# A two-layer graph network on one core: the first normalisation on ScalarE, input loads on SyncE's queue, and a new order for every engine

## The chip, the core and the metric

The kernel runs on one core of a Trainium2 chip. Its engines work side by side and meet only by semaphores: TensorE (PE, matrix products), VectorE (DVE), ScalarE (ACT), GpSimd (POOL), and SyncE (SP), which here only issues transfers; ACT can issue transfers too. The metric is the device time of one execution in microseconds (us); the less the better.

## The reference

For each of 32 graphs there are a matrix x (256 nodes by 256 features) and a weighted adjacency matrix adj (256 x 256). Two layers follow, each with a residual and a normalisation of the rows:

```python
# layer 0
y = x @ w ; s = y @ a
A = tanh((s[:, None] + s[None, :]) / 8) * 8
A = where(A >= 0, A, 0.1 * A)
A = exp(A) * adj
A = A / sum(A, -1) * sum(adj, -1)
x = layernorm(x + A @ x @ w)
# layer 1
Xw = x @ Wv + bv ; sj = Xw @ aw[:d] ; si = Xw @ aw[d:]
alpha = adj * exp(leaky_relu(sj[None, :] + si[:, None] + ab, 0.2))
transition = alpha / (sum(alpha, -1) + 1e-12)
H = sum over k = 0, 1, 2 of (transition^k @ x) @ Wk[k] + bk[k]
x = layernorm(x + relu(H))
```

layernorm subtracts the mean of a row and divides by sqrt(variance + 1e-5).

## The kernel before

The work is cut by graph. A graph's 256 nodes lie on 128 partitions, two to each (T = 2), so a matrix is a tile of 128 x 512 numbers of fp32. Every step of a graph is a small function, and each engine has a list of such steps, written out by hand: a `straight` part for the start, a `steady` loop of 3 blocks of 8 graphs (24 graphs), and a `straight` part for the tail. In `steady` the number beside a step says how many graphs back it works: `(turn, 3)` in the round of graph g turns graph g - 3. An engine follows its list in order; a step that waits holds all that stand behind it.

The steps of a graph, in order of need. PE `embed` computes y = x @ w and the column s into the PSUM tile pY. DVE `s0_column` takes s; SP `send_s0` and `spread_s0` write it to memory and read it back as a row on all partitions (s_row, s_all). ACT `tanh` (tile E0), DVE `leaky0`, ACT `exp_0`, POOL `times_adj0` (L614) make the attention matrix; ACT `keep_y` moves y out of PSUM and `sum_adj` sums the rows of adj. PE `attend0` (L318) multiplies, into pY again. DVE `residual0` (L717 to L728) forms h = x + r * (A @ y) in X1 and signals h_ready, which is also what frees pY. DVE `stats0` and `moments0` give mean and variance, POOL `std0` (L603, L605) gives 1 / sqrt(variance + eps), and DVE `norm0` (L768) normalises X1 in place:

```python
last = nc.vector.tensor_scalar(X1[:, g.place, t, :], X1[:, g.place, t, :], mv0[:, g.slot, t, 0:1],
                               rstd0[:, g.slot, t:t + 1], ALU.subtract, ALU.mult)
```

PE `turn` (L328) transposes X1 into pT; ACT `high` (L521) and DVE `low` (L785) split it into two fp16 parts; PE `weights2`, `weights1`, `weights0` (L338) multiply by the three weight matrices into pX, p1 and p0. DVE `s1_columns`, SP `send_s1` and `spread_s1`, ACT `z`, DVE `leaky1`, ACT `exp_1`, POOL `times_adj1` (L618) make the second attention matrix E1; ACT `keep_G` and `keep_V1`, DVE `keep_V0` empty the PSUM tiles. PE `hop1` (L365), DVE `add_V1` (L753 to L762), PE `hop2` (L375), DVE `residual1`, `relu_add` and `stats1`, POOL `std1`, DVE `shift` (L821), ACT `finish` (L537) and `store` end it. `finish` does the second normalisation as scale and bias of one ACT instruction, with the bias -mean * rstd that `shift` makes.

In the start and the tail, where there is no time for the way through memory, PE spreads s by a product with ones (`spread_s0`, `spread_s1`, L383, L392). Before anything else DVE prepares constants: `products_sj` and `products_si` need the weights wv, aw, bv and ab; `largest_entries` needs W; POOL's `sum_bias` (L596, L598) needs bk_all, and its result is first used by `keep_V0`. While the first input is under way PE multiplies tiles of ones (`stay_warm`).

PE's steady round is `weights1` 5, `embed` 0, `turn` 3, `hop1` 5, `attend0` 2, `weights2` 3, `hop2` 5, `weights0` 3. SP loads the inputs of graphs 0 to 3; ACT issues the 28 others of each of the four kinds (xT_in, x_in, adj_in, adj_rows), between its own steps. SP's steady round has the sends and spreads alone.

## Time and profile before

| | |
|---|---|
| median of 3 runs | 415.51 us (415.18 to 415.59) |
| the profiled execution's own time | 415.27 us |
| its span, first to last instruction | 413.3 us |
| granted TensorE clock, mean | 0.992 of full |
| busy: PE, DVE, ACT, POOL | 386.0, 334.8, 227.2, 159.9 us |
| DMA queue q10 (ACT's) | 39.72 MB |
| DMA queue q1 (SP's) | 11.73 MB |

The profile's page gives busy times and groups of instructions by line; the waits tell for whom an engine stood idle; the timeline lists an engine's instructions in order, with the idle time ahead of each in brackets. Matmuls overlap, so a duration in the timeline is longer than the distance to the next start, and the distance between starts is what a step costs. Small idle times on an engine that others wait for add up; on one for which nobody waits they don't matter.

### The profile page before, as it was taken

What the parts mean: (1) busy time and instruction counts of PE and PEld (TensorE: products, weight loads), DVE (VectorE), ACT (ScalarE), POOL (GpSimd) and SP (SyncE); (2) the same over time, 40 slices, a digit from 0 to 9 for tenths busy, and PEclk for the clock granted to TensorE, in tenths of its full rate; (3) what the DMA queues carried; (4) which work ended last, traced back from release to release, by engine and by line L of the source; (5) the groups of instructions that cost most, each with busy time, mean ns of one, the idle gap of its engine ahead of it and who ended that gap; (6) DMA issues with size and microseconds to landing.
All of it is one profiled execution on the core that took longest, in us unless ns stands there. A gap on an engine that the chain in (4) does not pass through costs nothing.

```text
span 413.3 us, 7802 instructions
## 1 busy us (share of the span) xinstructions
PE 386.0 (93%) x2383; PEld 327.4 (79%) x2383; DVE 334.8 (81%) x1013; ACT 227.2 (55%) x517; POOL 159.9 (39%) x205
## 2 busy tenths in 40 slices
PE   8578999999999999999999999999999999999882
PEld 8467888888888888888888888888888888888771
DVE  0849888888888888888888888888888878968984
ACT  1545565556565655655565556565655565447334
POOL 0232244443334444433344434334444433523431
PEclk9989999999999999999999999999999999999998
DMA  6955356764567445573465554672558642101012
GB/s 212 387 201 117 71 86 145 146 130 153 147 100 112 143 140 152 130 149 126 95 125 147 142 148 131 152 112 95 143 137 137 149 143 26 40 14 39 17 62 102
DMA packets 40948, 51.70 MB, mean 125 GB/s; under 512 B 11616, under 2 KB 20192, under 8 KB 40928
## 3 DMA queue, kind: packets, MB, share of 16 engines
q10 hardware_dynamic: 22512, 39.72, 38.3%
q1 hardware_dynamic: 18416, 11.73, 11.9%
q8 instruction: 10, 0.16, 0.2%
q14 instruction: 10, 0.08, 0.1%
HBM read 42.99 MB, written 8.44 MB: 124 GB/s over the span
## 4 chain that ended last, share of the span: by engine, by line
PE 47%; DVE 22%; POOL 18%; ACT 5%; issue 4%; DMA 3%; ACTq 1%; POOLq 0%; DVEq 0%
PE pX L365 13%; PE pY L318 12%; DVE X L768 11%; PE pX L338 8%; POOL E L614 7%; POOL rstd L605 6%; PE pT L328 5%; PE pU L375 4%; DVE E L775 4%; POOL var L603 4%; ACT E L490 3%; DMA bk_all<-in_bk 3%; PE p L338 3%; DVE X L725 2%; PE pY L306 1%
## 5 line engine op out<-in xcount | busy, mean ns | idle before, releaser
L614 POOL TENSOR_TENSOR E<-E,adj_in 128x512 f32<-128x512 f32 x32 | 41.7, 1304 | 141.1 <-ACT E L490 141.1
L338 PE MATMUL p<-Wh,XT 128*128 128x256 f16 x512 | 90.4, 272 | 0.4 <-issue 0.4
L338 PE MATMUL p<-Wl,XT 128*128 128x256 f16 x256 | 69.5, 271 | 0.0
L318 PE MATMUL pY<-y,E 128*128 128x257 f32 x248 | 60.7, 388 | 4.8 <-POOL E L614 4.7
L365 PE MATMUL pX<-G,E 128*128 128x257 f32 x256 | 61.4, 382 | 2.4 <-DVE U L759 1.1
L375 PE MATMUL pU<-U,E 128*128 128x256 f32 x256 | 60.8, 380 | 0.1
L768 DVE TENSOR_SCALAR X<-X,mv,rstd 128x256 f32<-128x256 f32 x64 | 48.9, 803 | 14.8 <-POOL rstd L605 14.6
L318 PEld LDWEIGHTS pY<-y,E 128*128 128x128 f32 x248 | 49.2, 200 | 11.2 <-POOL E L614 5.3
L306 PE MATMUL pY<-w_a,xT_in 128*128 128x257 f32 x240 | 57.4, 381 | 0.2 <-DMA xT_in<-in_xT 0.2
L338 PEld LDWEIGHTS p<-Wh,XT 128*128 128x128 f16 x512 | 49.4, 96 | 7.5 <-issue 0.8
L605 POOL TENSOR_TENSOR rstd<-var,minus_half 128x2 f32<-128x2 f32 x64 | 53.1, 830 | 5.0
L365 PEld LDWEIGHTS pX<-G,E 128*128 128x128 f32 x256 | 47.8, 196 | 7.9 <-issue 2.2
L375 PEld LDWEIGHTS pU<-U,E 128*128 128x128 f32 x256 | 48.0, 196 | 4.5 <-DVE U L759 0.3
L618 POOL TENSOR_TENSOR E<-E,adj_in 128x512 f32<-128x512 f32 x32 | 41.3, 1290 | 22.9 <-ACT E L517 22.9
L306 PEld LDWEIGHTS pY<-w_a,xT_in 128*128 128x128 f32 x240 | 44.6, 196 | 4.5 <-issue 0.3
L521 ACT ACTIVATE XT<-pT 128x512 f16<-128x512 f32 x32 | 19.1, 596 | 52.1 <-PE pT L328 52.1
L338 PE MATMUL pX<-Wh,XT 128*128 128x258 f16 x256 | 47.4, 273 | 0.1
L603 POOL TENSOR_TENSOR var<-mv,eps 128x2 f32<-128x2 f32 x64 | 22.7, 355 | 63.2 <-DVE mv L747 62.8
L490 ACT ACTIVATE E<-E 128x512 f32<-128x512 f32 x32 | 20.2, 630 | 47.6 <-DVE E L775 47.6
L537 ACT ACTIVATE res<-H,shift,rstd 128x256 f32<-128x256 f32 x64 | 34.8, 592 | 16.8 <-DVE shift L821 16.3
L517 ACT ACTIVATE E<-E 128x512 f32<-128x512 f32 x32 | 20.2, 630 | 34.2 <-DVE E L780 34.1
L338 PE MATMUL pX<-Wl,XT 128*128 128x258 f16 x128 | 34.9, 272 | 0.0
(94 smaller groups left out, 611.8 us busy)
## 6 DMA issues: line engine op xcount, KB each, us to landing
result<-res ACTq DMA_DIRECT2D x32, 256.0 KB, 4.4
xT_in<-in_xT ACTq DMA_DIRECT2D x28, 256.0 KB, 4.9
adj_in<-in_adjT ACTq DMA_DIRECT2D x28, 256.0 KB, 4.9
adj_rows<-in_adj ACTq DMA_DIRECT2D x28, 256.0 KB, 3.8
x_in<-in_x ACTq DMA_DIRECT2D x28, 256.0 KB, 4.6
s_all<-s_row SPq DMA_DIRECT2D x55, 128.0 KB, 4.0
xT_in<-in_xT SPq DMA_DIRECT2D x4, 256.0 KB, 7.9
adj_rows<-in_adj SPq DMA_DIRECT2D x4, 256.0 KB, 11.7
```

What stands on the lines that cost most here:

```text
L306: last = nc.tensor.matmul(bank[:, t, 0:D + 1], xT_in[:, g.slot, c, t:N:T], w_a[:, c, :], start=(c == 0), stop=(c == C - 1))
L318: last = nc.tensor.matmul(bank[:, t, 0:D + 1], E0[:, g.slot, j, t:N:T], y[:, g.slot, j, :], start=(j == 0), stop=(j == T - 1))
L338: last = nc.tensor.matmul(bank[:, t, 0:hi - lo], XT[:, g.half, xp, c, t, :], wp[:, c, lo:hi], start=(n == 0), stop=(n == 3 * C - 1))
L365: last = nc.tensor.matmul(pX[:, t, 0:D + 1], E1[:, g.slot, j, t:N:T], G[:, g.slot, j, :], start=(j == 0), stop=(j == T - 1))
L375: last = nc.tensor.matmul(pU[:, t, :], E1[:, g.slot, j, t:N:T], U[:, g.slot, j, :], start=(j == 0), stop=(j == T - 1))
L490: nc.scalar.activation(E0[:, g.slot], E0[:, g.slot], ACT.Exp, scale=8.0).then_inc(exp0, 1)
L537: last = nc.scalar.activation(res[:, g.slot, t, :], H[:, g.slot, t, :], ACT.Identity, bias=shift1[:, g.slot, t:t + 1], scale=rstd1[:, g.sl ...
L603: nc.gpsimd.tensor_tensor(var[:, g.slot], mv[:, g.slot, :, 1], eps[:, :], ALU.add).then_inc(var_ready, 1)
L605: nc.gpsimd.tensor_tensor(rstd[:, g.slot], var[:, g.slot], minus_half[:, :], ALU.pow)\
L614: nc.gpsimd.tensor_tensor(E0[:, g.slot], E0[:, g.slot], adj_in[:, g.place], ALU.mult).then_inc(E0_ready, 1)
L618: nc.gpsimd.tensor_tensor(E1[:, g.slot], E1[:, g.slot], adj_in[:, g.place], ALU.mult).then_inc(E1_ready, 1)
L768: last = nc.vector.tensor_scalar(X1[:, g.place, t, :], X1[:, g.place, t, :], mv0[:, g.slot, t, 0:1], rstd0[:, g.slot, t:t + 1], ALU.subtra ...
```

## The change

ACT does `norm0` now, as scale and bias; DVE makes the bias in a small step `shift0`. `relu_add` waits for `X1_ready`, since X1 is written by another engine. All loads are issued by SP. Every list is new, and the steady loop begins at graph 7 in place of 6. In it, `embed` waits for h_ready of 2 graphs back in place of 3, and `sum_bias` stands behind three of POOL's products. The diff, cut to its core:

```diff
-FIRST = 6
+FIRST = 7
@@ SP
-            straight(((xT_first, 0), (xT_first, 1), (rows_first, 0), (adj_first, 0), (xT_first, 2), (x_first, 0),
-                      (xT_first, 3), (rows_first, 1), (adj_first, 1), (x_first, 1), (rows_first, 2), (adj_first, 2),
-                      (x_first, 2), (rows_first, 3), (adj_first, 3), (x_first, 3), (send_s0, 4), (spread_s0, 4),
-                      (send_s0, 5), (send_s1, 2)))
-            steady(sp, ((spread_s0, 1), (send_s0, 0), (spread_s1, 4), (send_s1, 3)))
+            straight(((next_xT, 0), (next_xT, 1), (next_rows, 0), (next_adj, 0), (next_xT, 2), (next_x, 0),
+                      (next_xT, 3), (next_rows, 1), (next_adj, 1), (next_x, 1), (next_rows, 2), (next_adj, 2),
+                      (next_x, 2), (next_rows, 3), (next_adj, 3), (next_x, 3), (next_xT, 4), (next_adj, 4),
+                      (next_rows, 4), (next_xT, 5), (next_xT, 6), (next_adj, 5), (next_adj, 6), (send_s0, 4),
+                      (spread_s0, 4), (next_x, 4), (next_rows, 5), (send_s0, 5), (next_xT, 7), (send_s1, 2),
+                      (next_x, 5), (next_rows, 6), (spread_s0, 5), (next_x, 6), (send_s0, 6)))
+            steady(sp, ((next_x, 0), (spread_s1, 5), (spread_s0, 1), (send_s1, 4), (next_rows, 0), (next_xT, -1),
+                        (next_adj, 0), (send_s0, 0)))
@@ PE
-            def embed(g, bank_sem=h_ready, ahead=-3):
+            def embed(g, bank_sem=h_ready, ahead=-2):
-            def attend0(g, bank_sem=y_kept, ahead=2):
+            def attend0(g, bank_sem=y_kept, ahead=1):
-            def weights2(g, bank_sem=U_ready, ahead=-2):
+            def weights2(g, bank_sem=U_ready, ahead=-3):
-            def hop1(g, bank_sem=G_kept, ahead=1):
+            def hop1(g, bank_sem=G_kept, ahead=2):
...
-            straight(((embed, 0, None), (embed, 1, None), (spread_s0, 0, None), (embed, 2, y_kept, -2),
-                      (spread_s0, 1, None), (embed, 3, y_kept, -2), (attend0, 0), (turn_top, None),
...
+            straight(((embed, 0, None), (embed, 1, None), (spread_s0, 0, None), (spread_s0, 1, None),
+                      (attend0, 0, y_kept, 0), (attend0, 1, y_kept, 0), (embed, 2), (spread_s0, 2, None),
+                      (turn_top, 0, None), (spread_top, 0, top_scaled, 0), (embed, 3), (turn, 0, up_ready, 0),
+                      (attend0, 2, y_kept, 0), (spread_s0, 3, tanh0, -3), (need_W2, None), (weights2, 0, y_kept, 3),
...
-            steady(pe, ((weights1, 5), (embed, 0), (turn, 3), (hop1, 5), (attend0, 2), (weights2, 3), (hop2, 5),
-                        (weights0, 3)))
+            steady(pe, ((weights1, 4), (attend0, 2), (hop1, 6), (turn, 3), (embed, 0), (hop2, 6), (weights0, 4),
+                        (weights2, 3)))
...
-                      (weights1, -1), (spread_s1, -1, h_ready, 0), (weights0, -2), (hop2, -2), (hop1, -1, G_kept, 0),
+                      (weights0, -2), (spread_s1, -1, z1, -1), (hop2, -2), (weights1, -1), (hop1, -1, G_kept, 0),
                       (weights0, -1), (hop2, -1)), B)
@@ ACT
+            def norm0(g):
+                done(act, shift0_ready, g)
+                for t in range(T):
+                    last = nc.scalar.activation(X1[:, g.place, t, :], X1[:, g.place, t, :], ACT.Identity,
+                                                bias=minus_mean0[:, g.slot, t:t + 1], scale=rstd0[:, g.slot, t:t + 1])
+                last.then_inc(X1_ready, 1)
...
-            steady(act, ((exp_1, 5), (keep_G, 4), (keep_V1, 5), (next_rows, -2), (high, 3), (keep_y, 0), (finish, 6),
-                         (sum_adj, -1), (tanh, 1), (next_adj, -2), (store, 6), (next_x, -1), (next_xT, -2),
-                         (exp_0, 1), (z, 4)))
+            steady(act, ((z, 5), (high, 3), (sum_adj, 1), (exp_1, 5), (tanh, 1), (keep_V1, 4), (exp_0, 1), (store, 7),
+                         (keep_y, 0), (keep_G, 3), (norm0, 2), (finish, 6)))
@@ POOL
-            straight(((sum_bias, None), (times_adj0, 0), (times_adj0, 1), (std0, 0), (times_adj0, 2), (std0, 1),
-                      (std0, 2), (times_adj1, 0), (times_adj0, 3), (times_adj0, 4)))
-            steady(pool, ((std0, 3), (times_adj1, 5), (std1, 6), (times_adj0, 1)))
+            straight(((times_adj0, 0), (times_adj0, 1), (std0, 0), (std0, 1), (times_adj0, 2), (sum_bias, None),
+                      (times_adj0, 3), (std0, 2), (times_adj1, 0), (std0, 3), (times_adj0, 4), (times_adj1, 1),
+                      (std0, 4)))
+            steady(pool, ((times_adj0, 2), (std1, 7), (times_adj1, 5), (std0, 2)))
@@ DVE
-            def norm0(g):
+            def shift0(g):
                 done(dve, rstd0_ready, g)
...
+                nc.vector.scalar_tensor_tensor(out=minus_mean0[:, g.slot], in0=mv0[:, g.slot, :, 0], scalar=-1.0,
+                                               in1=rstd0[:, g.slot], op0=ALU.mult, op1=ALU.mult)\
+                    .then_inc(shift0_ready, 1)
...
+                done(dve, X1_ready, g)
...
-            steady(dve, ((s1_columns, 4), (leaky0, 2), (stats0, 3), (residual1, 6), (moments0, 3), (leaky1, 5),
-                         (relu_add, 6), (norm0, 3), (stats1, 6), (moments1, 6), (s0_column, 0), (keep_V0, 4),
-                         (shift, 6), (low, 3), (add_V1, 5), (residual0, 2)))
+            steady(dve, ((low, 4), (moments0, 3), (leaky0, 2), (residual1, 7), (shift0, 3), (relu_add, 7),
+                         (stats1, 7), (s1_columns, 4), (moments1, 7), (keep_V0, 5), (shift, 7), (residual0, 2),
+                         (add_V1, 6), (leaky1, 5), (s0_column, 0), (stats0, 2)))
```

The parts of the lists for start and tail that are left out are rearranged in the same manner; each step of each graph stands in them once, as before.

## Rows read from the trace of the kernel before

**Rows 1.** The page, its first lines: span and busy time of each engine.

```profile
span 413.3 us, 7802 instructions
...
PE 386.0 (93%) x2383; PEld 327.4 (79%) x2383; DVE 334.8 (81%) x1013; ACT 227.2 (55%) x517; POOL 159.9 (39%) x205
```

**Rows 2.** Waits of PE: line, waited for whom: us in total, times, longest.

```profile
PE pT L328 <- DVE X L768: 7.7, 26, 0.8
PE pY L318 <- POOL E L614: 4.7, 2, 4.3
```

**Rows 3.** Timeline of PE, one steady graph: start, duration, line, operation, idle before.

```profile
199.89 0.66 PE L328 MATMUL pT<-identity,X 128*128 128x128 f32 x4 [0.32 <-DVE X L768]
200.38 1.91 PE L365 MATMUL pX<-G,E 128*128 128x257 f32 x8
202.13 1.90 PE L318 MATMUL pY<-y,E 128*128 128x257 f32 x8
...
209.62 1.91 PE L306 MATMUL pY<-w_a,xT_in 128*128 128x257 f32 x8
...
211.76 0.66 PE L328 MATMUL pT<-identity,X 128*128 128x128 f32 x4 [0.23 <-DVE X L768]
```

**Rows 4.** Timeline of PE in the tail, a `turn` that doesn't wait.

```profile
372.59 0.60 PE L328 MATMUL pT<-identity,X 128*128 128x128 f32 x4
```

**Rows 5.** Timeline of DVE and POOL beside rows 3, and DVE later.

```profile
202.54 0.15 DVE L753 TENSOR_SCALAR den<-pX 128x2 f32<-128x2 f32 x1
...
202.92 0.88 DVE L759 SCALAR_TENSOR_TENSOR U<-pX,r,V 128x256 f32<-128x256 f32 x2
...
204.06 0.17 DVE L717 RECIPROCAL inv<-pY 128x2 f32<-128x2 f32 x1 [0.26 <-PE pY L318]
...
204.58 0.88 DVE L725 SCALAR_TENSOR_TENSOR X<-pY,r,x_in 128x256 f32<-128x256 f32 x2
...
210.03 1.67 DVE L768 TENSOR_SCALAR X<-X,mv,rstd 128x256 f32<-128x256 f32 x2 [0.58 <-POOL rstd L605]
...
209.96 1.27 POOL L618 TENSOR_TENSOR E<-E,adj_in 128x512 f32<-128x512 f32 x1
...
351.79 0.73 DVE L768 TENSOR_SCALAR X<-X,mv,rstd 128x256 f32<-128x256 f32 x2
```

**Rows 6.** Groups by line: busy us, mean ns of one, idle before.

```profile
L768 DVE TENSOR_SCALAR X<-X,mv,rstd 128x256 f32<-128x256 f32 x64 | 48.9, 803 | 14.8 <-POOL rstd L605 14.6
...
L537 ACT ACTIVATE res<-H,shift,rstd 128x256 f32<-128x256 f32 x64 | 34.8, 592 | 16.8 <-DVE shift L821 16.3 <-ACT res L537 0.5
...
L821 DVE SCALAR_TENSOR_TENSOR shift<-mv,rstd 128x2 f32<-128x2 f32 x32 | 5.0, 158 | 10.1 <-POOL rstd L605 10.1
```

**Rows 7.** Timeline of DVE, ACT, POOL and PE in the start.

```profile
10.72 0.43 DVE L650 CUSTOM_DVE_ANT_0 product<-wv,aw_all 128x256 f32<-128x256 f32 x1 [4.08 <-DMA ab_all<-in_ab]
...
14.96 0.63 ACT L490 ACTIVATE E<-E 128x512 f32<-128x512 f32 x1 [0.27 <-DVE E L775]
...
18.24 0.73 POOL L596 TENSOR_TENSOR b_sum<-bk_all 128x256 f32<-128x256 f32 x1 [16.46 <-DMA bk_all<-in_bk]
...
19.79 1.71 POOL L614 TENSOR_TENSOR E<-E,adj_in 128x512 f32<-128x512 f32 x1
...
21.55 3.48 PE L318 MATMUL pY<-y,E 128*128 128x257 f32 x8 [4.29 <-POOL E L614]
```

**Rows 8.** Busy time by stretch: length, each engine (instructions), granted clock, DMA, GB/s.

```profile
20.00:25.00 5.00, 3.45 (x10) 2.73 (x11) 0.38 (x1) 1.91 (x6) 2.73 (x2) 0.66 1.05 387
```

**Rows 9.** DMA issues to landing: whole span, then those at 3.42 and 6.16.

```profile
s_all<-s_row SPq DMA_DIRECT2D x55, 128.0 KB, 4.0
...
s_row<-s SPq DMA_DIRECT2D x55, 1.0 KB, 4.3
...
adj_in<-in_adjT SPq DMA_DIRECT2D x1, 256.0 KB, 8.2
...
adj_in<-in_adjT SPq DMA_DIRECT2D x1, 256.0 KB, 11.2
```

More of the change, by code:

```diff
@@ L256, in _, with next_xT, next_x, next_adj @@
             sp.dma_start(w_a[:, :, 0:D], w.rearrange("(p c) o -> p c o", c=C)).then_inc(ld_w, 16)
-            def xT_first(g):
+            def next_xT(g):
                 load_xT(sp, g)
-            def x_first(g):
+            def next_x(g):
                 load_x(sp, g)
-            def adj_first(g):
+            def next_adj(g):
                 load_adj(sp, g)
-            def rows_first(g):
+            def next_rows(g):
                 load_rows(sp, g)
@@ L394, in spread_s1, with turn_top, spread_top @@
                 last.then_inc(row1_spread, 1)
-            def turn_top():
+            def turn_top(g, bank_sem, ahead=0):
+                freed(pe, g, bank_sem, ahead)
                 pe.wait_ge(top_ready, 1)
                 nc.tensor.transpose(pT[0:K + 1, 0, 0, :], top[:, :], identity32[:, :]).then_inc(top_turned, 1)
-            def spread_top():
+            def spread_top(g, bank_sem, ahead=0):
+                freed(pe, g, bank_sem, ahead)
                 pe.wait_ge(top_scaled, 1)
@@ L424, in _ @@
             pe.wait_ge(wa_ready, 1)
-            straight(((embed, 0, None), (embed, 1, None), (spread_s0, 0, None), (embed, 2, y_kept, -2),
-                      (spread_s0, 1, None), (embed, 3, y_kept, -2), (attend0, 0), (turn_top, None),
-                      (spread_s0, 2, None), (spread_top, None), (embed, 4, h_ready, -4), (attend0, 1),
-                      (spread_s0, 3, tanh0, -3), (need_scales, None), (turn, 0, None), (attend0, 2), (need_W10, None),
-                      (weights1, 0, tanh0, 1), (need_W2, None), (weights2, 0, h_ready, 1), (weights0, 0, tanh0, 3),
-                      (turn, 1), (spread_s1, 0, tanh0, 2), (embed, 5), (weights2, 1, G_kept, -1), (weights0, 1),
-                      (turn, 2), (hop1, 0), (spread_s1, 1, z1, -1), (attend0, 3), (weights2, 2), (hop2, 0, z1, 1),
-                      (weights0, 2)))
@@ new lines, in _ @@
+            steady(pe, ((weights1, 4), (attend0, 2), (hop1, 6), (turn, 3), (embed, 0), (hop2, 6), (weights0, 4),
+                        (weights2, 3)))
+            straight(((weights1, -5), (attend0, -3), (turn, -4), (hop1, -7), (weights0, -5), (embed, -1),
+                      (weights2, -4), (hop2, -7), (turn, -3), (hop1, -6), (weights0, -4), (attend0, -2),
+                      (weights2, -3), (hop2, -6), (weights1, -4), (hop1, -5), (weights1, -3), (turn, -2),
+                      (spread_s1, -3, h_ready, 1), (hop2, -5), (weights2, -2), (attend0, -1, z1, -2), (hop1, -4),
+                      (weights1, -2), (spread_s1, -2, h_ready, 1), (weights0, -3), (hop1, -3, U_ready, -1),
+                      (hop2, -4), (turn, -1), (hop1, -2, U_ready, -1), (hop2, -3), (weights2, -1, U_ready, -1),
+                      (weights0, -2), (spread_s1, -1, z1, -1), (hop2, -2), (weights1, -1), (hop1, -1, G_kept, 0),
@@ new lines, in _ @@
+            steady(act, ((z, 5), (high, 3), (sum_adj, 1), (exp_1, 5), (tanh, 1), (keep_V1, 4), (exp_0, 1), (store, 7),
+                         (keep_y, 0), (keep_G, 3), (norm0, 2), (finish, 6)))
+            straight(((high, -4), (z, -6), (tanh, -2), (exp_1, -6), (norm0, -3), (keep_G, -4), (high, -3),
+                      (exp_0, -2), (keep_y, -1), (z, -5), (sum_adj, -2), (exp_1, -5), (keep_V1, -5), (sum_adj, -1),
+                      (keep_G, -3), (keep_V1, -4), (norm0, -2), (tanh, -1), (z, -4), (high, -2), (exp_0, -1),
+                      (z_spread, -3), (exp_1, -4), (keep_V1, -3), (keep_G, -2), (exp_1, -3), (store, -8),
+                      (finish, -7), (z_spread, -2), (exp_1, -2), (norm0, -1), (store, -7), (keep_V1, -2), (high, -1),
+                      (finish, -6), (store, -6), (z_spread, -1), (keep_G, -1), (exp_1, -1), (finish, -5), (store, -5),
+                      (keep_V1, -1), (finish, -4), (finish, -3), (store, -4), (store, -3), (finish, -2), (store, -2),
@@ L762, in add_V1 @@
                 last.then_inc(U_ready, 1)
-            def norm0(g):
+            def shift0(g):
                 done(dve, rstd0_ready, g)
-                for t in range(T):
-                    last = nc.vector.tensor_scalar(X1[:, g.place, t, :], X1[:, g.place, t, :], mv0[:, g.slot, t, 0:1],
-                                                   rstd0[:, g.slot, t:t + 1], ALU.subtract, ALU.mult)
-                last.then_inc(X1_ready, 1)
+                nc.vector.scalar_tensor_tensor(out=minus_mean0[:, g.slot], in0=mv0[:, g.slot, :, 0], scalar=-1.0,
+                                               in1=rstd0[:, g.slot], op0=ALU.mult, op1=ALU.mult)\
+                    .then_inc(shift0_ready, 1)
             def leaky0(g):
```

111 lines of the change are left out of this document (46 added, 65 removed).

## The prediction, made before the change was run

> **What bounds the kernel now.** I read the page's busy line first, then the waits of PE, then the timeline of one graph, then the start. PE is busy for 386.0 of 413.3 us [rows 1], so the time is PE's work plus the stretches in which PE gets nothing. PE's work is not changed in amount, and it runs in a fixed order; therefore I only count what PE loses, before and after. The list of waits has two large items: the transposes of `turn` wait for DVE's first normalisation, 7.7 us in 26 waits, and `attend0` of graph 0 waits 4.3 us for POOL [rows 2].
>
> In the steady loop (24 graphs) a graph takes 211.76 - 199.89 = 11.87 us. A step of eight fp32 products takes 202.13 - 200.38 = 1.75. `embed` starts at 209.62, so its issue is over at 211.37, and `turn` begins only at 211.76: 0.39 lost [rows 3]. `turn` itself lasts 0.66 after that wait and 0.60 where it doesn't wait [rows 3, 4], so a graph loses 0.39 + 0.06 = 0.45, and PE's own pace is 11.42 us. What `turn` waits for is L768: two instructions that begin at 210.03, as soon as POOL has given rstd, and last 1.67 together [rows 5].
>
> Over the whole run: from the first `embed` (about 7.5) to the last `hop2` PE has 32 x 11.42, less that last step's 1.75, plus 9 row spreads of some 0.44 and two tiny products, some 368 us. The trace has 396 there, so 28 are lost, and 24 x 0.45 = 10.8 of them in the steady loop. I put 12 into the start (up to the `turn` of graph 3 near 57) and the rest, some 5, into the tail.
>
> **Part 1: the normalisation goes to ScalarE.** DVE loses 64 instructions, 48.9 us, mean 803 ns, and gets 32 small ones (`shift0`, the form of L821, 158 ns, 5.0 us in all): 334.8 - 48.9 + 5.0 = 291 us. ACT gets 64 of the form of L537, 592 ns each by its group: 227.2 + 37.9 = 265 us, 64% of the span [rows 1, 6]. Neither is a bound by amount. The cost in latency is about nothing: 0.16 for shift0 and at most 2 x 0.59 for norm0 in place of 1.67 [rows 5, 6]. What counts is the order. In the new PE loop, `attend0` of a graph is followed by hop1, turn, embed, hop2, weights0, weights2, weights1, attend0, hop1, and then by its own `turn`: 11.42 + 1.75 = 13.2 us from the end of `attend0` to `turn`. The chain in between (residual0 1.4, statistics and moments about 1, POOL's pair 0.9 to 1.6, shift0, norm0 1.1) needs some 6. ACT comes to norm0 after keep_G, which must wait for weights2 and DVE's s1 columns; I place it some 1.8 us ahead of `turn`. So the 0.45 goes.
>
> A row shows why L768 was so slow: 1.67 us for two beside POOL's product with adj, which runs from 209.96 for 1.27, and 0.73 for two where POOL is idle [rows 5]. The Trainium skill, page "SBUF — State Buffer", section "SBUF: two separate sides", says that VectorE in a two-port mode and GpSimd take one port pair by an exclusive lock, and that ScalarE has its own; the rows agree. By that rule alone norm0 on ACT never stretches, and the time would be that of my forecast.
>
> What is late next? The new order puts `embed` behind hop1 and turn of the same round and lets it wait for residual0 of the graph whose `attend0` has just filled pY (h_ready, 2 back in place of 3). Between them lie 1.75 + 0.44 = 2.19 us. residual0 begins 0.18 after the last product's issue (202.13 + 1.75 = 203.88, against 204.06) and ends at 205.46: 1.58 us [rows 3, 5]. 0.61 to spare, if DVE is free at that moment. The same holds for `hop2`, which follows hop1 by turn and embed, 2.19 us; add_V1 takes 202.54 to 203.80 = 1.26, plus 0.18: 0.75 to spare [rows 5]. DVE has 291/334.8 of its old load, some 9 of 11.4 us, and my walk through its list by the old durations brings it to residual0 about half a microsecond ahead of need. So I leave 0.05 per graph for collisions: between 0 and 0.45 is possible. Gain: 24 x 0.40 = 9.6, and at most 10.8.
>
> **Part 2: the start.** POOL's list began with sum_bias, which waited for bk_all till 18.24; the first product with adj began at 19.79 though ACT had begun exp_0 at 14.96, and PE began `attend0` at 21.55 after 4.29 idle. That idle PE then ran the step in 3.48 rather than 1.75: the granted clock between 20 and 25 is 0.66, between the two levels, 2.4 and 1.2 GHz [rows 7, 8]. In the change sum_bias stands behind three products, and embeds 2 and 3 behind `attend0` of graphs 0 and 1. Walk: DVE still waits for the constants till 10.72 [rows 7], so PE's second row spread is at 12.6 as before; exp_0 of graph 0 ends near 14; adj of graph 0 has landed at 3.42 + 8.2 = 11.6; so `attend0` of graph 0 is at 15.4, PE idle for 2.3. adj of graph 1 lands at 6.16 + 11.2 = 17.4 [rows 9], its product ends at 18.7, PE idle 1.6 more. embed 2 follows at 20.5, embed 3 near 25, `turn` of graph 0 near 27.5, and from there I find every operand ready in time. PE reaches the first steady round at 57.8 with 42.6 us of work done since 7.5: 7.7 lost. The clock: before it fell after 4.3 idle; here the idle is 4.9 in three pieces, so I charge the same 1.7 once (bounds 0 and 3.5, for one or two `attend0` at half clock). Start: 12 - 7.7 - 1.7 = 2.7 gained, between 0.9 and 4.3.
>
> **Part 3: loads on SP's queue.** 112 loads leave ACT's queue. They were issued beside ACT's work and no PE wait of [rows 2]'s size came from them; ACT is no bound by amount, so I give nothing for that. In the new SP list two loads and the two spreads alternate, and three loads stand ahead of send_s0, each waiting for old events (a slot freed four graphs ago). A small transfer takes 4.3 and a spread 4.0 [rows 9]. From the end of `embed` to the `attend0` of the same graph lie 2 x 11.42 - 5.7 = 17.1 us in the new order; 8.3 for the transfers and about 4 for column, tanh, leaky, exp and product leave 4.8 spare. So nothing, as long as the transfers aren't held up.
>
> **Part 4: the tail.** The last six steps of PE are the same kind with the same cover (spread of s1, then 1.75 and 1.31 of work, then hop1 of the last graph). I take 0, bounds 2 either way.
>
> **Sum**, against the profiled execution's own 415.27 (413.3 of span and 2.0 around it; the median of the runs is 415.51, 0.2 more): 415.5 - 9.6 - 2.7 - 0 = 403.2 us. The floor of the terms is 415.5 - 10.8 - 4.3 - 2 = 398.4.
>
> **Rivals.**
> (A) A new wait takes the place of `turn`'s. pY has one buffer, and DVE's list has shift, which waits for POOL, ahead of residual0: where POOL's rstd comes 0.5 late, embed and hop2 are late. Against it: the walk above; for it: spare times of 0.6 that a walk by mean durations can't promise in each round, and POOL's collisions with DVE's two-input operations. If half the stall comes back: 24 x 0.22 = 5.4, 408.4; all of it: 24 x 0.45 less the 1.2 already left, 412.8.
> (B) The start gives nothing: idle in three pieces costs the clock twice, or adj of graph 1 comes later. 415.5 - 9.6 - 0 = 405.9.
> (C) Slower: small transfers behind loads. In the old kernel sends and spreads had q1 for themselves after the start, and 256 KB loads had q10. adj of graph 1 lands 5.8 us after that of graph 0 with four others between, 1.16 each [rows 9]; three loads ahead of both small transfers add 7.0, the chain from embed to attend0 is 15.3 + 4 = 19.3, and the period (19.3 + 5.7) / 2 = 12.5. That gives 415.5 + 24 x (12.5 - 11.87) - 2.7 = 427.9. It decides from the point where the two together take 14.3 in place of 8.3 (a period of 11.98). Against it: the sender's operand, s0, is ready some 5 us after the loads ahead of it were issued, and the spread is behind only one load.
> The Trainium skill, page "DMA: Bandwidth & Descriptors", section "Queues, rings and completion order", says that an engine consumes a ring's descriptors in order and goes round-robin between queue rows by the packet. That speaks for (C), since small transfers lose their own row; no row here shows small transfers behind loads on one queue in the steady loop.
>
> **Chances.** Forecast 0.60, (A) 0.20 (half and all alike), (B) 0.12, (C) 0.08. The time is the forecast's, 403.2. Its own range is 399 to 406. The range for 8 in 10 runs from 398.4, all terms at their best, to 411, which takes in (B) and the milder half of (A); what lies above is (C) and the rest of (A), and a little lies below. 0.2% is 0.8 us, about what a measurement of this kernel can tell from no change. Forecast, (A) and (B) are all faster by more than that: 0.92, less 0.04 for cases between (A) and (C), which gives faster 0.88, same 0.04, slower 0.08.
>
> **What would show it.** Part 1: PE's wait at `turn` for the normalisation near zero, and 11.4 to 11.5 us from turn to turn. (A): a PE wait at L306 or L375 for DVE. Part 2: `attend0` of graph 0 near 15.4 and of graph 1 near 18.7, and the granted clock around them. Part 3: s_row and s_all landing in about 4 us; (C) shows 7 or more and ACT's tanh waiting for s_all. The prediction fails if ACT, in list order, holds `high` or keep_G back for finish or z, which I excluded only by a walk in which it has 0.9 us to spare.

## The result, and the profile after

The changed kernel takes 397.26 us (median; 396.20 to 398.54), the kernel before 415.35 in the same comparison: a ratio of 0.9567 (95% interval 0.9537 to 0.9597). I had said 403.2, with a range from 398.4 to 411, so the time lies below the range. The profiled execution took 397.21. Of two kernels below, one execution each ran in a slower state of the chip, and their figures leave it out.

The page of the changed kernel, beside [rows 1], with two kinds of the DMA issues beside [rows 9]:

```profile
span 395.4 us, 7875 instructions
...
PE 379.3 (96%) x2383; PEld 333.9 (84%) x2383; DVE 322.0 (81%) x981; ACT 260.3 (66%) x581; POOL 152.2 (38%) x205
...
q14 instruction: 11, 0.09, 0.1%
...
s_all<-s_row SPq DMA_DIRECT2D x55, 128.0 KB, 5.0
s_row<-s SPq DMA_DIRECT2D x55, 1.0 KB, 4.4
```

The waits of PE, beside [rows 2] (line, waited for whom: us in total, times, longest):

```profile
PE pY L323 <- POOL E L613: 2.7, 1, 2.7
...
PE pX L370 <- POOL E L617: 1.0, 1, 1.0
...
PE pT L333 <- ACT X L485: 0.6, 2, 0.4
```

The 26 waits of `turn` have become two, and `attend0` of graph 0 waits 2.7 in place of 4.3. Nothing of their size has come in. The timeline of PE in a steady graph, beside [rows 3]:

```profile
199.73 1.90 PE L370 MATMUL pX<-G,E 128*128 128x257 f32 x8
201.47 0.60 PE L333 MATMUL pT<-identity,X 128*128 128x128 f32 x4
201.90 1.91 PE L311 MATMUL pY<-w_a,xT_in 128*128 128x257 f32 x8
203.65 1.89 PE L380 MATMUL pU<-U,E 128*128 128x256 f32 x8
205.37 0.27 PE L343 MATMUL p<-Wh,XT 128*128 128x256 f16 x1
...
209.31 1.91 PE L323 MATMUL pY<-y,E 128*128 128x257 f32 x8
211.06 1.90 PE L370 MATMUL pX<-G,E 128*128 128x257 f32 x8
```

From hop1 to hop1 it is 211.06 - 199.73 = 11.33 us, and each step begins where the last one's issue ends: 1.74 + 0.43 + 1.75 + 1.72 + 3.94 + 1.75 = 11.33. So PE loses nothing in this graph, and 11.33 is its own pace, the sum of its steps. The other engines beside it (timeline of DVE, ACT and POOL):

```profile
200.33 0.88 DVE L725 SCALAR_TENSOR_TENSOR X<-pY,r,x_in 128x256 f32<-128x256 f32 x2
...
206.96 1.21 DVE L767 SCALAR_TENSOR_TENSOR minus_mean<-mv,rstd 128x2 f32<-128x2 f32 x1
...
210.29 1.08 ACT L485 ACTIVATE X<-X,minus_mean,rstd 128x256 f32<-128x256 f32 x2
...
206.88 1.26 POOL L613 TENSOR_TENSOR E<-E,adj_in 128x512 f32<-128x512 f32 x1
```

residual0 ends at 201.21, 0.7 ahead of `embed` at 201.90. norm0 ends at 211.37, 1.4 ahead of the next `turn` at 212.80. The start (timeline of PE; then busy time by stretch, with the granted clock third from the right, ahead of the DMA share and GB/s):

```profile
8.36 1.91 PE L311 MATMUL pY<-w_a,xT_in 128*128 128x257 f32 x8
...
16.25 3.23 PE L323 MATMUL pY<-y,E 128*128 128x257 f32 x8 [2.70 <-POOL E L613]
19.28 2.41 PE L323 MATMUL pX<-y,E 128*128 128x257 f32 x8
```

```profile
15.00:20.00 5.00, 3.75 (x10) 3.07 (x11) 3.54 (x10) 3.58 (x15) 2.47 (x2) 0.69 1.05 389
20.00:25.00 5.00, 4.23 (x20) 3.20 (x19) 4.21 (x16) 0.66 (x2) 0.54 (x2) 0.97 0.93 317
```

**Where the time went.** At 11.33 per graph PE's work from the first `embed` to the start of the last `hop2` is 32 x 11.33 - 1.75 + 9 x 0.44 + 0.4 = 365.2. The span divides into PE's lead-in, this work, what PE loses, and the end after the last hop2. I count the start up to the `turn` of graph 3, the loop as the 24 periods from there to the `turn` of graph 27, and the tail from there on. These two turns, before and after:

```profile
57.17 0.65 PE L328 MATMUL pT<-identity,X 128*128 128x128 f32 x4 [0.30 <-DVE X L768]
...
342.82 0.66 PE L328 MATMUL pT<-identity,X 128*128 128x128 f32 x4 [0.55 <-DVE X L768]
```

```profile
53.15 0.60 PE L333 MATMUL pT<-identity,X 128*128 128x128 f32 x4
...
326.13 0.60 PE L333 MATMUL pT<-identity,X 128*128 128x128 f32 x4
```

| us | before | after | gained |
|---|---|---|---|
| lead-in, to the first `embed` | 7.48 | 8.36 | -0.88 |
| lost in the start | 12.1 | 9.0 | 3.1 |
| lost in the 24 periods of the loop | 13.7 | 1.06 | 12.6 |
| lost in the tail | 5.15 | 2.2 | 2.95 |
| PE's work | 365.2 | 365.2 | 0 |
| from the last `hop2` to the end | 9.67 | 9.58 | 0.1 |
| span | 413.3 | 395.4 | 17.9 |

Before, the 24 periods are 11.90 each in the mean, 0.57 over 11.33. PE's steps up to the `turn` of graph 3, added at the lengths they have where nothing waits, are 37.6 us before and 35.8 after, of 49.69 and 44.79. After, the 24 periods are 272.98 us together where 24 x 11.33 is 271.92, and nearly all of the 1.06 lies in the first of them, which lasts 12.32; the others are 11.33 or 11.34. In the tail, the waits of PE before name two that are gone or smaller after:

```profile
PE pX L365 <- DVE U L759: 1.1, 1, 1.1
PE pX L365 <- POOL E L618: 1.1, 1, 1.1
```

The first, a hop1 that waited for add_V1, has no counterpart in the new tail. The second, the last hop1, still waits for POOL's product, 1.0 us. The rest of the tail's gain is several waits of at most half a microsecond each, among them `attend0` for POOL (0.39) and a spread of s1 (0.34).

The lead-in is no work of the change: its 40 warming products took 7.30 us here, 6.10 before, and between 6.43 and 7.61 in the kernels below, none of which touched them.

### The profile page after: what moved, and what is told of

The parts are those of the page before. It is cut to its first block, busy times and chain, and to the rows that moved or that the text cites. A ratio compares the mean times of both kernels' runs of the same rounds, so it can differ in the third digit from the quotient of the medians.

```text
span 395.4 us, 7875 instructions
## 1 busy us (share of the span) xinstructions
PE 379.3 (96%) x2383; PEld 333.9 (84%) x2383; DVE 322.0 (81%) x981; ACT 260.3 (66%) x581; POOL 152.2 (38%) x205
## 4 chain that ended last, share of the span: by engine, by line
PE 82%; DVE 9%; ACT 2%; issue 2%; POOL 2%; DMA 2%; SPq 0%; POOLq 0%; DVEq 0%
PE p L343 18%; PE pY L311 13%; PE pX L370 12%; PE pY L323 12%; PE pU L380 11%; PE pX L343 10%; PE pT L333 3%; PE pU L426 2%; DMA s_all<-s_row 2%; DVE H L808 1%; DVE bn L739 1%; DVE E L774 1%; DVE E L779 1%; DVE H L799 1%; ACT E L477 1%
## 5 line engine op out<-in xcount | busy, mean ns | idle before, releaser
L343 PE MATMUL p<-Wh,XT 128*128 128x256 f16 x512 | 94.1, 272 | 0.0
L530 ACT ACTIVATE G<-pX,down 128x512 f32<-128x512 f32 x32 | 22.0, 688 | 60.7 <-DVE s L832 60.7
L370 PEld LDWEIGHTS pX<-G,E 128*128 128x128 f32 x256 | 49.5, 196 | 7.0 <-POOL E L617 1.3
L380 PEld LDWEIGHTS pU<-U,E 128*128 128x128 f32 x256 | 49.6, 196 | 5.4 <-DVE U L759 0.3
L323 PEld LDWEIGHTS pY<-y,E 128*128 128x128 f32 x248 | 46.8, 199 | 7.8 <-POOL E L613 2.9
L602 POOL TENSOR_TENSOR var<-mv,eps 128x2 f32<-128x2 f32 x64 | 24.6, 385 | 72.5 <-DVE mv L747 72.5
L604 POOL TENSOR_TENSOR rstd<-var,minus_half 128x2 f32<-128x2 f32 x64 | 44.2, 691 | 5.0
L485 ACT ACTIVATE X<-X,minus_mean,rstd 128x256 f32<-128x256 f32 x64 | 34.6, 590 | 1.7 <-DVE minus_mean L767 1.7
L767 DVE SCALAR_TENSOR_TENSOR minus_mean<-mv,rstd 128x2 f32<-128x2 f32 x32 | 32.2, 1006 | 3.2 <-POOL rstd L604 1.5
L491 ACT ACTIVATE E<-E 128x512 f32<-128x512 f32 x32 | 20.1, 630 | 17.2 <-DVE E L774 17.2
```

Source lines behind the costliest of these rows:

```text
L323: last = nc.tensor.matmul(bank[:, t, 0:D + 1], E0[:, g.slot, j, t:N:T], y[:, g.slot, j, :], start=(j == 0), stop=(j == T - 1))
L343: last = nc.tensor.matmul(bank[:, t, 0:hi - lo], XT[:, g.half, xp, c, t, :], wp[:, c, lo:hi], start=(n == 0), stop=(n == 3 * C - 1))
L370: last = nc.tensor.matmul(pX[:, t, 0:D + 1], E1[:, g.slot, j, t:N:T], G[:, g.slot, j, :], start=(j == 0), stop=(j == T - 1))
L380: last = nc.tensor.matmul(pU[:, t, :], E1[:, g.slot, j, t:N:T], U[:, g.slot, j, :], start=(j == 0), stop=(j == T - 1))
L485: last = nc.scalar.activation(X1[:, g.place, t, :], X1[:, g.place, t, :], ACT.Identity, bias=minus_mean0[:, g.slot, t:t + 1], scale=rstd0[ ...
L602: nc.gpsimd.tensor_tensor(var[:, g.slot], mv[:, g.slot, :, 1], eps[:, :], ALU.add).then_inc(var_ready, 1)
```

## The experiments

Three questions: is it ScalarE, or the order of the lists, that frees `turn` (the first three kernels); what the start is worth and through what (the next three); and how near a new wait is (rival (A)), which the kernels that slow DVE ask. Two try a price that the new order and the new queue might have, and the last takes by itself the wait that I had not seen in the loop.

**The changed kernel with norm0 back on DVE, in shift0's place.**

```diff
-                nc.vector.scalar_tensor_tensor(out=minus_mean0[:, g.slot], in0=mv0[:, g.slot, :, 0], scalar=-1.0,
-                                               in1=rstd0[:, g.slot], op0=ALU.mult, op1=ALU.mult)\
-                    .then_inc(shift0_ready, 1)
+                for t in range(T):
+                    last = nc.vector.tensor_scalar(X1[:, g.place, t, :], X1[:, g.place, t, :], mv0[:, g.slot, t, 0:1],
+                                                   rstd0[:, g.slot, t:t + 1], ALU.subtract, ALU.mult)
+                last.then_inc(X1_ready, 1)
...
-                         (keep_y, 0), (keep_G, 3), (norm0, 2), (finish, 6)))
+                         (keep_y, 0), (keep_G, 3), (finish, 6)))
```

> The changed kernel with all its new lists, but the first normalisation is done by VectorE again, at the place where shift0 stood. Theory 'order': the wait at turn went because the new lists leave some 13 us between attend0 and turn; the engine matters little. In the changed kernel shift0 takes 1.0 us in the mean on VectorE (a tiny step stretched beside GpSimd's product), so two instructions of 0.4 to 1.35 in its place cost 0.5 more per graph, and VectorE had about 0.6 to spare ahead of residual0: 397 to 401 us. Rival 'engine': it is ScalarE's freedom from VectorE's list that took the wait away; then VectorE is late for embed and hop2 by half a microsecond or more per graph: 24 x 0.5 = 12, so about 409.

Measured 411.05 (409.85 to 412.77), ratio to the kernel before 0.9896 (0.9876 to 0.9917). The number is the rival's, but not by its mechanism. The steady period is 11.36, and `turn` doesn't wait. The page's instruction queue, PE's waits and the timeline of DVE show something else:

```profile
q14 instruction: 21, 0.17, 0.2%
```

```profile
PE pX L343 <- DVE XT L784: 7.3, 2, 3.7
```

```profile
154.80 0.69 DVE L784 SCALAR_TENSOR_TENSOR XT<-pT,XT 128x512 f16<-128x512 f32 x1 [5.02 <-issue]
...
250.88 0.69 DVE L784 SCALAR_TENSOR_TENSOR XT<-pT,XT 128x512 f16<-128x512 f32 x1 [5.11 <-issue]
```

DVE stands still twice for 5 us with nothing to wait for, at the first step of its loop body, 96.08 apart; eight graphs need 8 x 11.33 = 90.6, so each stall costs 5.4. The queue that brings instructions carries 21 packets, against 11. I took this for DVE's code being read again at each jump back, the body having grown too long, and tested that next.

**The same, with one wait less in each of the eight unrolled graphs** (relu_add's wait for X1_ready, which DVE itself now signals).

```diff
-                done(dve, X1_ready, g)
```

> The first experiment again (changed kernel, first normalisation on VectorE), but relu_add no longer waits for X1_ready, which VectorE itself now signals. That takes eight wait instructions out of VectorE's loop body. Theory 'code': the two stalls of 5 us at the jumps of VectorE's loop, where nothing but instruction reads on q14 is to be seen (21 packets in place of 11), come from a body that had just outgrown what is kept of the code; with the shorter body they go, and with them 2 x 3.7 us of wait and the half clock after each: 399 to 402 us, q14 back at 10 or 11. Rival 'engine': VectorE with the normalisation is late of itself, and the time stays near 411.

Measured 399.37 (399.14 to 400.26), ratio 0.9631 (0.9613 to 0.9649). Eight instructions fewer take away 11.7 us: the queue is back at 11 packets, and no stall is left. That is two stalls of 5.4 and a little of the clock. DVE's arithmetic is the same in both, so the stalls came with these eight wait instructions, and the packets come and go with them. That it is the length of the loop body that counts, and not something else about these waits, is my reading; no other length was run. What is left is 2.1 us above the changed kernel. By the two traces it doesn't lie in the loop, whose 24 periods take 272.68 us against 272.98: the start is 0.75 longer, the tail 2.2, where a hop1 waits 1.1 for POOL's product and another 0.6 for add_V1, and the lead-in is 0.7 shorter. So ScalarE instead of VectorE, by itself, gives 2 to 3 us in the new lists, nothing of it in the loop, and keeps DVE's loop body short besides; the new lists give the rest.

**The old lists with norm0 on ScalarE**, behind keep_G, and shift0 on DVE in norm0's old place.

```diff
-            steady(act, ((exp_1, 5), (keep_G, 4), (keep_V1, 5), (next_rows, -2), (high, 3), (keep_y, 0), (finish, 6),
+            steady(act, ((exp_1, 5), (keep_G, 4), (norm0, 3), (keep_V1, 5), (next_rows, -2), (high, 3), (keep_y, 0), (finish, 6),
```

> The kernel before with its old lists, only the first normalisation moved to ScalarE (norm0 put behind keep_G in its steady list, ahead of high elsewhere) and the small step shift0 in its old place on VectorE. Theory 'order': nothing is gained. shift0 falls beside GpSimd's product with adj, which stretched it to 1.2 us in the changed kernel's trace, and norm0 takes 1.08 after it: 2.3 in place of 1.67 on the chain rstd to turn. Up to 24 x 0.6 = 15 us slower, 415 to 430. Rival 'engine': shift0 takes 0.16 and norm0 1.08, so the chain is 0.43 shorter than 1.67 and the whole wait at turn goes: 24 x 0.43 = 10 us, about 405.

Measured 435.17 (434.56 to 435.46), ratio 1.049 (1.0472 to 1.0507). Its waits of PE, and the timeline of POOL, DVE and ACT:

```profile
PE pT L329 <- ACT X L493: 30.4, 31, 1.8
```

```profile
207.06 1.27 POOL L627 TENSOR_TENSOR E<-E,adj_in 128x512 f32<-128x512 f32 x1
207.13 1.22 DVE L776 SCALAR_TENSOR_TENSOR minus_mean<-mv,rstd 128x2 f32<-128x2 f32 x1 [0.58 <-POOL rstd L614]
...
208.38 0.60 ACT L493 ACTIVATE X<-X,minus_mean,rstd 128x256 f32<-128x256 f32 x1 [1.20 <-DVE minus_mean L776]
```

The move alone, with norm0 at this place of ScalarE's list, makes the kernel slower, by 20 us. The period is 12.52 in the mean against 11.90, some 15 of the 20; the rest lies ahead of the loop and behind it. shift0 computes two numbers a lane, and takes 1.22 us beside POOL's product; in the changed kernel the first one, at 26.42, takes 0.15. Then ScalarE adds 1.1. In the old lists this whole chain stands in front of `turn`; in the new ones it has a round's time. The Trainium skill, page "SBUF — State Buffer", section "SBUF: two separate sides", says that a VectorE operation with two inputs in SBUF and a GpSimd one that reads SBUF take the shared pair of ports by an exclusive lock. The trace agrees: 1.22 and 1.21 beside a product, 0.15 alone, and both times the small step ends within 0.03 us of the product.

**The kernel before with the bias sum behind the third product on POOL, and the changed kernel with it back in front.**

```diff
-            straight(((sum_bias, None), (times_adj0, 0), (times_adj0, 1), (std0, 0), (times_adj0, 2), (std0, 1),
+            straight(((times_adj0, 0), (times_adj0, 1), (std0, 0), (times_adj0, 2), (sum_bias, None), (std0, 1),
```

> The kernel before with one edit: sum_bias stands behind GpSimd's third product with adj in place of ahead of the first. exp_0 of graph 0 ends near 15.6, so the product ends near 16.9, and PE, which ends embed 3 at 17.1, no longer idles for 4.3 us nor runs attend0 at half clock (1.7). Theory: 3 to 6 us faster, 409.5 to 412.5, as much as the whole start of the change brings. Rival: the constants (W lands at 16.5, scales, low_W) are next in the start and take it back: within 1 us of 415.4.

```diff
-            straight(((times_adj0, 0), (times_adj0, 1), (std0, 0), (std0, 1), (times_adj0, 2), (sum_bias, None),
+            straight(((sum_bias, None), (times_adj0, 0), (times_adj0, 1), (std0, 0), (std0, 1), (times_adj0, 2),
```

> The changed kernel with sum_bias put first on GpSimd again. Theory: the product of graph 0 begins near 19.8 in place of 14.8, attend0 of graph 1 can begin only near 22.5 in place of 19.3, and the clock still falls once: 3 to 4 us slower, 400 to 401.5 us. Rival: PE's later waits in the start (spread, top, turn, low_W, together some 2.5 us) swallow it: under 1.5 us, below 398.8.

The first took 410.70 (410.64 to 410.78), ratio 0.9898 (0.9881 to 0.9914): 4.3 us gained, as expected. The second took 402.36 (401.64 to 402.45), ratio 0.9691 (0.9675 to 0.9707): 5.1 us lost against the changed kernel, more than expected. PE in the one and in the other:

```profile
16.95 1.90 PE L318 MATMUL pY<-y,E 128*128 128x257 f32 x8
```

```profile
21.03 3.79 PE L323 MATMUL pY<-y,E 128*128 128x257 f32 x8 [7.65 <-POOL E L613]
24.62 2.96 PE L323 MATMUL pX<-y,E 128*128 128x257 f32 x8
```

In the old order, embeds 2 and 3 stand ahead of `attend0` of graph 0. With the bias sum out of the way PE comes to it without an idle moment, and its clock stays whole (granted 1.00 from 10 to 25). From the first `embed` to the `turn` of graph 3 that is 44.58 us, against 49.69: 5.1 gained, of which a longer lead-in takes 0.7 back. In the new order, the embeds stand behind, PE is idle for 2.7, and two steps run at half clock, 3.23 - 1.91 and 2.41 - 1.91: 1.8 more. So the bias sum is worth more than the whole gain of the start, 3.1, and what else is new in the start gives 2 of it back. The second kernel's `attend0` takes 3.79, nearly twice 1.91: granted 0.65, 0.50 and 0.82 in the three stretches of 5 us from 15.

**Warming products ahead of the first two attend0s.**

```diff
+            def warm_gap0():
+                stay_warm(12)
...
+            def warm_gap1():
+                stay_warm(3)
...
-            straight(((embed, 0, None), (embed, 1, None), (spread_s0, 0, None), (spread_s0, 1, None),
-                      (attend0, 0, y_kept, 0), (attend0, 1, y_kept, 0), (embed, 2), (spread_s0, 2, None),
+            straight(((embed, 0, None), (embed, 1, None), (spread_s0, 0, None), (spread_s0, 1, None), (warm_gap0, None),
+                      (attend0, 0, y_kept, 0), (warm_gap1, None), (attend0, 1, y_kept, 0), (embed, 2), (spread_s0, 2, None),
```

> The changed kernel with products of ones (12 and 3, into a PSUM bank that nobody holds then) for PE in the two gaps of the start, ahead of attend0 of graph 0 and of graph 1. Theory: the half clock of some 3.4 us in the start follows the 2.7 us of idle ahead of attend0; with the gap filled the clock stays at 2.4 GHz, attend0 of graph 0 takes 1.9 in place of 3.2 and that of graph 1 begins when its operand is there, near 18.8: 1 to 1.7 us faster, 395.6 to 396.3. Rival: the clock falls all the same, or E0 of graph 1 comes later than I think: within 0.5 of 397.3.

Measured 397.25 (395.61 to 397.97), ratio 0.9554 (0.9529 to 0.9578): no difference from the changed kernel that could be told. Yet the clock was granted whole in every stretch of the start, and `attend0` took 2.01 both times. Where that went is seen in the timeline of PE at the end, of this kernel first and then of the changed one, at the same four steps (the first `turn` of the tail's list, the next one, a hop1, the last hop2):

```profile
334.19 0.60 PE L333 MATMUL pT<-identity,X 128*128 128x128 f32 x4
...
342.71 0.66 PE L333 MATMUL pT<-identity,X 128*128 128x128 f32 x4
...
361.83 2.01 PE L370 MATMUL pX<-G,E 128*128 128x257 f32 x8 [0.31 <-POOL E L623]
...
385.48 2.00 PE L380 MATMUL pU<-U,E 128*128 128x256 f32 x8
```

```profile
335.73 0.60 PE L333 MATMUL pT<-identity,X 128*128 128x128 f32 x4
...
344.02 0.60 PE L333 MATMUL pT<-identity,X 128*128 128x128 f32 x4
...
362.36 1.90 PE L370 MATMUL pX<-G,E 128*128 128x257 f32 x8
...
385.82 2.00 PE L380 MATMUL pU<-U,E 128*128 128x256 f32 x8
```

PE is 1.54 us ahead as it leaves the steady loop, 1.31 at the next `turn`, 0.53 at the hop1, which waits for POOL, and 0.34 at the last hop2. The gain is real, and most of it is given back in the tail, where PE comes earlier to operands that are not there yet. Which chain holds them I have not traced further.

**weights0 ahead of hop2**, so that a graph's fp16 steps fall into two groups.

```diff
-            steady(pe, ((weights1, 4), (attend0, 2), (hop1, 6), (turn, 3), (embed, 0), (hop2, 6), (weights0, 4),
+            steady(pe, ((weights1, 4), (attend0, 2), (hop1, 6), (turn, 3), (embed, 0), (weights0, 4), (hop2, 6),
```

> The changed kernel with weights0 ahead of hop2 in PE's steady round, so fp16 and fp32 products alternate twice per graph, as in the kernel before, and not once. Question: why is PE's own pace 11.33 us and not the 11.42 of the prediction? Theory 'hidden wait': a change of type costs nothing, and the missing 0.07 to 0.09 was weights2 waiting for add_V1's result in the kernel before: 397 +- 1 us and 11.33 per graph here. Rival 'switch': each further change of type costs some 0.07: 11.40 per graph, 399 us.

Measured 397.28 (395.64 to 399.17), ratio 0.9567 (0.9524 to 0.9609), period 211.27 - 199.93 = 11.34. One change more from fp32 to fp16 and back in each graph costs nothing that is seen. By the way shift0's mean falls from 1006 to 488 ns, and DVE's busy time from 322.0 to 305.6 us, with no effect on the time: at this pace DVE's 16 us are not on the path.

**The loads issued by ScalarE, in the new lists.**

```diff
-            steady(sp, ((next_x, 0), (spread_s1, 5), (spread_s0, 1), (send_s1, 4), (next_rows, 0), (next_xT, -1),
-                        (next_adj, 0), (send_s0, 0)))
+            steady(sp, ((spread_s1, 5), (spread_s0, 1), (send_s1, 4), (send_s0, 0)))
...
+            steady(act, ((z, 5), (next_rows, 0), (high, 3), (sum_adj, 1), (exp_1, 5), (next_x, 0), (tanh, 1), (keep_V1, 4), (exp_0, 1),
+                         (store, 7), (keep_y, 0), (next_xT, -1), (next_adj, 0), (keep_G, 3), (norm0, 2), (finish, 6)))
```

> The changed kernel with the loads of graphs 4 to 31 issued by ScalarE again, between its own steps, and SP's lists with sends and spreads alone. Theory: the place of the loads is worth nothing; ScalarE has room, four issues of 0.35 to 0.45 each go beside its work: 397 +- 1.5 us, s_all landing in 4.0 us in place of 5.0. Rival: with norm0 on it ScalarE is full (8.1 us of 11.3 busy); the issues make it late for high or keep_G, and PE waits at weights2 or hop1 by some 0.3 per graph: 404 us or more.

Measured 403.9 (401.59 to 403.93), ratio 0.9768 (0.9713 to 0.9824), and the profiled execution 401.59. Neither expectation was met. The period is 11.33 in most rounds, and five rounds are longer, by 4.1 us together. s_all lands in 4.7 us and s_row in 5.7, so the small transfers were no quicker with a queue of their own. What PE waits for is this:

```profile
PE pY L308 <- DMA xT_in<-in_xT: 2.1, 3, 1.2
```

ScalarE issues the load of xT late, and `embed` is held up three times; this is about half of what the five rounds lose, and the other half I have not traced. This is one placement of mine in ScalarE's list, not the best; it shows that ScalarE's queue can cost time here, and leaves open whether a searched placement would.

**DVE slowed by 0.64 us per graph, then by 1.2,** by widening one or both of the tiny fills that stand ahead of the moments.

```diff
-        waiter0 = sb("waiter0", [P, SLOTS, 1])
-        waiter1 = sb("waiter1", [P, SLOTS, 1])
+        waiter0 = sb("waiter0", [P, SLOTS, 700])
+        waiter1 = sb("waiter1", [P, SLOTS, 700])
```

With waiter1 alone:

> The changed kernel with a longer memset (700 numbers per partition in place of 1) in moments1, so VectorE comes to std1, shift and residual0 later by 0.4 to 0.7 us per graph, with no instruction added. It asks how much room there is for rival (A). By the trace of the changed kernel there are 0.18 us ahead of residual0 and 0.69 between its end and embed: theory: about 0.8 us of room, so nothing is lost, 397 +- 1 us. Rival: the room is only a mean; some rounds lose, and the time is 399 to 405 with PE waits at L311 for VectorE.

With both:

> The experiment with the longer memset in moments1 (0.64 us), and the same in moments0: 1.2 us more for VectorE per graph, no instruction added. It asks for the point from which rival (A) decides, and its price. With 0.64 more, the trace shows residual0 right behind shift and ending 0.37 ahead of embed. Theory: 0.3 us of room is left, so 0.6 more costs 0.2 to 0.3 per graph in the 24 rounds, 5 to 7 us: 405 to 407, with PE waits at L311 and L380 for VectorE. Rival: VectorE still has spare time elsewhere in its round (some 1.2 us idle by the trace) and takes it up: 400 to 401.

The first took 399.8 (399.38 to 400.33), ratio 0.9639 (0.9623 to 0.9655). Its period is 211.00 - 199.67 = 11.33 at that place, and the 24 periods take 273.59 us against 272.98: 0.64 us more of DVE's work in each graph cost the steady loop 0.03 per graph. The start isn't longer, 44.79 us from the first `embed` to the `turn` of graph 3 in both, though the clock fell a second time (0.66 granted from 25 to 30). The 2.2 us by which the span is longer are 0.6 in the loop, 1.1 in the tail, where the last hop2 waits 0.4 for add_V1, and 1.0 behind it, less 0.5 of lead-in. The second took 415.25 (414.18 to 417.2), ratio 1.0 (0.9984 to 1.0016), and the whole gain is gone; I had expected 405 to 407. Its waits and its timeline of PE:

```profile
PE pY L311 <- DVE X L725: 2.8, 12, 0.3
...
PEld pY L311 <- issue: 8.2, 21, 0.5
PEld pX L370 <- issue: 5.1, 19, 0.3
```

```profile
199.74 1.89 PE L380 MATMUL pU<-U,E 128*128 128x256 f32 x8
...
209.03 0.60 PE L333 MATMUL pT<-identity,X 128*128 128x128 f32 x4
209.75 1.98 PE L311 MATMUL pY<-w_a,xT_in 128*128 128x257 f32 x8
211.57 1.89 PE L380 MATMUL pU<-U,E 128*128 128x256 f32 x8
```

The period is 11.83 here, and 11.92 in the mean of the 24: 286.07 us together, 13.1 more than in the changed kernel. `embed` comes 0.72 after `turn`, in place of 0.43, since residual0 is late, and most of the rest stands ahead of hop1, whose weight load idles 19 times. So rival (A)'s mechanism exists. With 0.64 us of extra DVE work per graph it costs 0.03, with 1.28 it costs 0.55. If each further microsecond costs one, it decides from 1.28 - 0.55 = 0.73 on, an estimate, where [rows 3, 5] gave me 0.61. The rest of the 17.9 us by which the span is longer is 0.9 in the start, 3.5 in the tail and 1.0 behind it, less 0.6 of lead-in; I had priced the loop too low, and these not at all.

**The kernel before with `low` ahead of `shift` on DVE.** In the old round add_V1 stood behind low.

```diff
-                         (shift, 6), (low, 3), (add_V1, 5), (residual0, 2)))
+                         (low, 3), (shift, 6), (add_V1, 5), (residual0, 2)))
```

> The kernel before with one swap in VectorE's steady list: low ahead of shift, so that add_V1 follows shift and begins some 0.25 us sooner after hop1. Theory: in the kernel before weights2 waited for add_V1 in each round (its weight load idle for 0.29 with nothing shown to wait for); here that wait is gone, attend0 to weights2 is 1.74 in place of 1.81. But the round of the kernel before is a loop through GpSimd and the normalisation, so turn may wait longer instead: between 413.3 and 415.1 us. Rival: 1.81 stays, and the 0.07 was something of PE's own.

The view that I had not read is the waits of PE's weight loads, in the kernel before:

```profile
PEld pX L338 <- issue: 6.7, 24, 0.3
```

24 waits of 0.28 us, one in each steady graph, ahead of weights2. With the two steps changed over, this line is gone, and weights2 begins 1.73 after `attend0`, where it was 1.81 before:

```profile
200.55 1.90 PE L318 MATMUL pY<-y,E 128*128 128x257 f32 x8
202.28 0.27 PE L338 MATMUL pX<-Wh,XT 128*128 128x258 f16 x1
```

Measured 413.92 (412.55 to 417.77), ratio 0.996 (0.994 to 0.9979): 1.6 us, and 24 x 0.08 is 1.9. The trace is that of the slowest of its executions, 417.77: in it three rounds are 1.4 to 1.8 us longer than the rest, while most of the others take 11.79 or 11.80, against 11.87 before.

## Why the prediction was wrong, and where it was right

Two terms of the sum were mis-sized, the steady loop and the tail, each by some 3 us. Either one alone would have left the time inside the range.

**The steady term failed.** "PE's own pace is 11.42 us" was wrong: it is 11.33. I had subtracted from one period the two losses that the list of PE's waits and one timeline gave, 0.39 and 0.06, and called what was left PE's own. A third loss was in it, the 0.08 at weights2. It hides in the list of the weight loads, under "issue" instead of under an engine's name, and in a step that lasts 1.81 where eight fp32 products need 1.74. The sum of the steps' own lengths would have shown it. A smaller error adds to it: the period that I read, 11.87, is one graph's, and the mean over 24 is 11.90. 0.09 + 0.03 = 0.12, times 24 is 2.9. The 0.05 per graph that I held back for collisions, 1.2 in all, was nearly right in sum, 1.06, but not in kind: it is one long period at the entry to the loop. So the steady term was 9.6 and measured 12.6. My upper end for it, 10.8, was no bound, because it rested on the same wrong pace, and so the floor of the range, 398.4, was none either.

**The tail failed too.** I took it as 0, with 2 either way; it gave 2.95, outside its bounds. Its losses fell from 5.15 to 2.2. I had counted it "the same kind with the same cover", but its list is another one, and I put it at nothing without a walk. That the new order of the tail brought this is read from the waits of the two traces; no run changes the tail alone.

**The start** was sized nearly rightly: I had 9.4 lost (7.7 and 1.7), and it is 9.0. By these terms its gain is 12 - 9.4 = 2.6, where I wrote 2.7; it measured 3.1. (The 1.7 sets a duration, 3.48, against a distance of starts, 1.75; 3.48 - 1.91 is 1.6.) `attend0` of graph 0 came at 16.25 (I said 15.4), of graph 1 at 19.28 (18.7), and the half clock took 1.8. What I didn't see is that the bias sum alone gives 5.1 and the rest of the new start takes 2 away.

**Together**: 403.2 against 397.21 of the profiled execution, 6.0 too high: 3.0 in the loop, 2.95 in the tail, 0.4 in the start, 0.2 from taking 415.5 for 415.27 and some 0.3 in the rest, less the 0.88 by which the lead-in was longer.

**The mechanism of Part 1** held: the wait at `turn` went, and nothing took its place. "What counts is the order" is shown by three kernels: the new lists without norm0 on ScalarE 399.37, norm0 on ScalarE without the new lists 435.17, both 397.26. "By that rule alone norm0 on ACT never stretches" held too (584 to 605 ns over all 64), but the collision moved to shift0, which I had put at 158 ns and which measured 1006: DVE is busy for 322 us, not 291. It cost the loop nothing that is seen: `weights0` ahead of hop2 brought its mean to 488 and left the time as it was. norm0 still ends 1.4 ahead of `turn`; I had said 1.8.

**Rival (A)** didn't occur, and the kernel with both fills widened, 415.25, shows how near it was: the spare time of 0.61 that I read from two rows is near the 0.73 estimated above. Half of the stall coming back, 24 x 0.22, is 5.3 and not 5.4. **(B)** didn't occur: PE idled 2.7 ahead of the first `attend0` (I had 2.3) and not at all ahead of the second (1.6), which followed the first one's half clock directly, and the start gave 3.1. **(C)** didn't: s_all landed in 5.0 us and s_row in 4.4, together 9.4 where 14.3 would have decided. The Trainium skill, page "DMA: Bandwidth & Descriptors", section "Queues, rings and completion order", says that a DMA engine takes a ring's descriptors in order. That small transfers behind loads would be late by whole loads is not what this trace shows, at 95 to 180 GB/s in the slices of the steady loop. **Part 3** at nothing is in line with the trace, though not separated by a run: my kernel with the loads on ScalarE had a late load of its own.

## What to carry to other kernels

Where one engine is busy for nine tenths of the span, work out its own pace by adding its steps from start to start, each at the length it has where nothing waits; don't subtract the waits that you found from a period, because what is left over still holds those that you didn't find. Read the waits of the weight loads and the "issue" lines as well: a count that equals the number of loop rounds was here a loss in each round. Walk the tail's list too when it is a new one. And before an operation is moved to another engine, ask whether the order would do it without the move; here the new lists gave nearly all of the gain, and the move alone, at the place I tried, cost 20 us.
